# Projection and rotation of queries and keys: a new order of the small steps, and the remainder of the queries formed on TensorE

**Trace summary.** The page is one execution under the profiler, slowest core; times in us unless marked ns, Lnnn a source line. Parts: engine busy times, 40 slices in busy tenths (PEclk is TensorE's granted clock), DMA queues, the critical chain, the costliest instruction groups (busy, mean ns, idle before and its releaser), DMA issues. The chain is left out here.

```text
span 1996.9 us, 27934 instructions
## 1 busy us (share of the span) xinstructions
PE 1813.2 (91%) x10057; PEld 1372.8 (69%) x10085; DVE 1368.9 (69%) x2455; ACT 946.5 (47%) x1783; POOL 784.6 (39%) x669
## 2 busy tenths in 40 slices
PE   6688887899999999996999499999999999999997
PEld 3466665455555555552676399999899999999996
DVE  7488874566656565562699598677677777777774
ACT  4222221355565555553344322556466565656663
POOL 0344456666566666632000022333333343343332
PEclk9899998799999999998999699999999999999999
DMA  8354555543334343322786731779888888888884
GB/s 328 124 169 143 167 174 165 137 88 83 82 87 98 88 98 87 86 46 82 249 293 230 231 97 35 201 247 267 243 244 270 261 266 263 270 260 249 271 258 91
DMA packets 171969, 355.80 MB, mean 178 GB/s; under 512 B 22740, under 2 KB 75734, under 8 KB 160152
## 3 DMA queue, kind: packets, MB, share of 16 engines
q1 hardware_dynamic: 144696, 287.66, 45.1%
q0 software_dynamic: 25600, 57.70, 13.8%
q10 hardware_dynamic: 1536, 8.66, 1.1%
HBM read 248.06 MB, written 103.58 MB: 176 GB/s over the span
## 5 line engine op out<-in xcount | busy, mean ns | idle before, releaser
L780 DVE TENSOR_REDUCE c_mx<-c_unit 128x2 f32<-128x832 f32 x256 | 253.0, 1020 | 212.2 <-PE c_unit L942 211.8
L864 ACT ACTIVATE c_e<-c_ps 128x512 f32<-128x512 f32 x416 | 244.8, 602 | 239.1 <-PE c_ps L956 211.7
L1549 DVE TENSOR_TENSOR f_w_low<-f_raw,f_w_high 128x704 fp32r<-128x704 f32 x256 | 221.6, 912 | 58.1 <-ACT f_w_high L1678 58.1
L752 POOL TENSOR_TENSOR c_es<-c_e 128x512 f32<-128x512 f32 x128 | 163.9, 1301 | 167.5 <-ACT c_e L864 167.5
L114 POOL DMA_INDIRECT ahead_rows<-kv_scratch,ahead_rowidx x208 | 197.4, 949 | 58.6 <-issue 56.2
L1516 POOL DMA_INDIRECT out<-f_y,f_row_at x64 | 114.8, 1794 | 257.7 <-DMA out<-f_y,f_row_at 112.2
L1678 ACT CAST f_w_high<-f_raw 128x704 fp32r<-128x704 f32 x256 | 185.7, 784 | 55.6 <-PE f_up L1754 55.6
L956 PE MATMUL c_ps<-c_q,ahead_kt 104*128 104x512 f32 x384 | 170.6, 457 | 5.7 <-ACT c_e L864 3.4
L1501 POOL TENSOR_TENSOR f_xs_low<-f_xraw,f_xs_high 128x512 fp32r<-128x512 f32 x32 | 44.8, 1401 | 310.2 <-ACT f_xs_high L1670 288.2
L942 PE MATMUL c_unit<-ahead_kt,c_q 96*128 96x416 f32 x512 | 150.6, 379 | 12.9 <-DVE c_mx L780 9.1
L1698 ACT ACTIVATE f_silu<-f_up 128x352 f32<-128x352 f32 x128 | 59.4, 464 | 203.5 <-PE f_up L1754 203.5
(11 more groups left out here) (223 smaller groups left out, 4318.4 us busy)
## 6 DMA issues: line engine op xcount, KB each, us to landing
f_raw<-w SPq DMA_DIRECT2D x64, 1408.0 KB, 6.7
f_raw<-w SPq DMA_DIRECT2D x64, 512.0 KB, 7.4
kv_scratch<-b_kvrow SPq DMA_DIRECT2D x32, 512.0 KB, 3.2
c_q<-qh_scratch SPq DMA_DIRECT2D x64, 256.0 KB, 5.2
f_raw<-w SPq DMA_DIRECT2D x64, 192.0 KB, 8.8
a_x<-x SPq DMA_DIRECT2D x8, 1024.0 KB, 10.4
xnt_scratch<-a_xt ACTq DMA_DIRECT2D x8, 1024.0 KB, 6.7
b_x<-xnt_scratch SPq DMA_DIRECT2D x8, 1024.0 KB, 6.2
```

The costliest lines, as they stand in the source:

```text
L752: nc.gpsimd.tensor_tensor(es[:, u, j], e[:, u, j], e[:, u, 4 + j], ALU.add).then_inc(added, 1)
L780: nc.vector.tensor_reduce(mx[:, h, 2 * m:2 * m + 2, j], unit_of("scores", g, h, p)[:, :, 0:SLOTS], AX_X, ALU.max).then_inc(s1_read, 1)
L864: nc.scalar.activation(e[:, tt % 2, n], ps[at % 2][:], ACT.Exp, scale=SCALE).then_inc(exp_done, 1)
L1549: nc.vector.tensor_tensor(w13[1][:, at], raw13[:, r % 2, k], w13[0][:, at].bitcast(F32), ALU.subtract).then_inc(w13_low, 1)
```

**Timings so far.**

| | before |
|---|---|
| median of 3 runs | 1998.62 us (1998.19 to 2002.31) |
| profiled execution: its time, its span | 1998.68 us, 1996.9 us |
| granted PE clock, mean of the span | 0.966 |
| busy share of the span: PE, DVE, ACT, POOL | 91%, 69%, 47%, 39% |
| first and last product of queries and cosine (start) | 87.9 us, 333.4 us |
| 100 to 130 us: PE, DVE, ACT, POOL busy | 26.34, 26.24, 7.45, 14.35 of 30 us |
| 250 to 280 us: PE, DVE, ACT, POOL busy | 24.91, 25.12, 6.32, 14.10 of 30 us |
| 310 to 340 us: PE, DVE, ACT, POOL busy | 26.86, 13.40, 6.91, 21.38 of 30 us |
| granted PE clock in the same three stretches | 1.00, 0.94, 1.00 |

**Task.**

```python
q = (hidden_states @ Wq + bq).reshape(bsz, q_len, 16, 32)
k = (hidden_states @ Wk + bk).reshape(bsz, q_len, 8, 32)
v = (hidden_states @ Wv + bv).reshape(bsz, q_len, 8, 32)
...
q = q * cos + rotate_half(q) * sin
k = k * cos + rotate_half(k) * sin
...
_, idx = jax.lax.top_k(routing, 409)
```

**Change tried.** Six things change, all in the projection stage. DVE multiplies the keys as soon as they are projected, and ACT copies the values after that. POOL rotates tile n before it forms the low part of the keys of tile n - 1. PE transposes the queries of tile n - 2, and does so between the two halves of the projection of tile n. The low part of the queries is no longer a subtraction on DVE: PE multiplies the high part by minus the identity and adds it to the transposed queries in PSUM, and ACT copies what is left. The order of ACT's steps follows from that, and SP stores tile n - 2 where it stored tile n - 1.

```diff
@@ SP
-                if n:
-                    store(n - 1)
+                if n >= 2:
+                    store(n - 2)
...
@@ DVE
-                dve.wait_ge(v_copied, n + 1)
+                dve.wait_ge(kv_projected, n + 1)
                 for part, to in enumerate((qkc, qks)):
                     nc.vector.tensor_tensor(heads(to[:, u, D:QK]), heads(pkv[u][:, 0:D // 2]), table(part, KV_HEADS), ALU.mult).then_inc(k_multiplied, 1)
-
-            def low_q(n):
-                u = n % 2
-                dve.wait_ge(qh_done, n + 1)
-                if n >= 2:
-                    dve.wait_ge(q_stored[u], 32 * (n // 2))
-                nc.vector.tensor_tensor(ql[:, u], pt[u][:], qh[:, u].bitcast(F32), ALU.subtract).then_inc(ql_done, 1)
...
-                while done < upto - 1:
-                    rank(done)
-                    done += 1
-                if n:
-                    low_q(n - 1)
                 while done < upto:
                     rank(done)
                     done += 1
...
@@ ACT
             def copy_v(n):
                 u = n % 2
-                act.wait_ge(kv_projected, n + 1)
+                act.wait_ge(k_multiplied, 2 * n + 2)
...
+            def high_q(n):
+                u = n % 2
                 act.wait_ge(turned, n + 1)
                 if n >= 2:
                     act.wait_ge(q_stored[u], 32 * (n // 2))
                 nc.scalar.copy(qh[:, u], pt[u][:]).then_inc(qh_done, 1)
+            def low_q(n):
+                act.wait_ge(remainder, n + 1)
+                nc.scalar.copy(ql[:, n % 2], pt[n % 2][:]).then_inc(ql_done, 1)
...
             for n in range(TILES):
                 a, jj = divmod(n, PER)
+                if n >= 2:
+                    high_q(n - 2)
                 if a + 1 < HALVES:
                     for k in SPLIT_AT[jj]:
                         split(a + 1, k)
+                if n:
+                    high_k(n - 1)
+                if n >= 2:
+                    low_q(n - 2)
                 copy_v(n)
-                if n:
-                    finish(n - 1)
...
@@ POOL
+                rotate(n)
                 if n:
                     low_k(n - 1)
-                rotate(n)
...
@@ PE
-                        else:
-                            pe.wait_ge(k_multiplied, 2 * n - 2)
+                    else:
+                        pe.wait_ge(v_copied, n - 1)
...
-                    last = nc.tensor.transpose(pt[u][:, g * P:(g + 1) * P], rot[:, u, g * P:(g + 1) * P], ident[:])
+                    last = nc.tensor.matmul(pt[u][:, g * P:(g + 1) * P], rot[:, u, g * P:(g + 1) * P], ident[:], is_transpose=True, start=(g == 0), stop=(g == 3))
                 last.then_inc(turned, 1)
+            def subtract_high(n):
+                pe.wait_ge(qh_done, n + 1)
+                nc.tensor.matmul(pt[n % 2][:], minus[:], qh[:, n % 2], start=False, stop=True, skip_group_check=True).then_inc(remainder, 1)
...
             for n in range(TILES):
-                project(n)
-                if n:
-                    turn(n - 1)
+                project(n, 0)
+                if n >= 2:
+                    turn(n - 2)
+                project(n, 1)
+                if n >= 2:
+                    if n == 2:
+                        pe.wait_ge(minus_set, 1)
+                    subtract_high(n - 2)
...
+            turn(TILES - 2)
             turn(TILES - 1)
+            subtract_high(TILES - 2)
+            subtract_high(TILES - 1)
```

More of the change, by code:

```diff
@@ L317, in project_and_rank @@
         ql = sb("b_ql", [P, 2, HEADS * DH], F32R)
+        minus = sb("b_minus", [P, P], F32R)
         lg = sb("b_lg", [P, HALF])
@@ L340, in project_and_rank @@
         turned, qh_done, ql_done = sem("b_turned"), sem("b_qh_done"), sem("b_ql_done")
+        minus_set, remainder = sem("b_minus_set"), sem("b_remainder")
         kh_done, kl_done = sem("b_kh_done"), sem("b_kl_done")
@@ L387, in _ @@
                     sp.dma_start(late_at[:], at[ROWS:P]).then_inc(late_in, 16)
+            store(TILES - 2)
             store(TILES - 1)
@@ L469, in _ @@
                                               pk[0:DH, ahead.FULL * ROWS:(ahead.FULL + 1) * ROWS].rearrange("p (g j) -> p g j", j=4)[:, :, j]).then_inc(ahead.indexed, 1)
-            low_q(TILES - 1)
         @block.scalar
@@ L486, in copy_v, with high_k @@
                 nc.scalar.copy(kvrow[:, u, :, 3 * DH:], heads(pkv[u][:, D // 2:])).then_inc(v_copied, 1)
-            def finish(n):
+            def high_k(n):
                 u = n % 2
@@ L497, in finish @@
                 nc.scalar.copy(qh[:, u], pt[u][:]).then_inc(qh_done, 1)
+            def low_q(n):
+                act.wait_ge(remainder, n + 1)
+                nc.scalar.copy(ql[:, n % 2], pt[n % 2][:]).then_inc(ql_done, 1)
+            act.wait_ge(consts, 32)
+            nc.scalar.activation(minus[:], ident[:], ACT.Copy, scale=-1.0).then_inc(minus_set, 1)
             for k in range(KD):
@@ L505, in _ @@
                         split(a + 1, k)
+                if n:
+                    high_k(n - 1)
+                if n >= 2:
+                    low_q(n - 2)
                 copy_v(n)
-                if n:
-                    finish(n - 1)
-            finish(TILES - 1)
+            high_q(TILES - 2)
+            high_k(TILES - 1)
+            low_q(TILES - 2)
+            high_q(TILES - 1)
+            low_q(TILES - 1)
         @block.gpsimd
@@ L559, in _, with project @@
         def _(pe):
-            def project(n):
+            def project(n, part):
                 u = n % 2
@@ L563, in project @@
                 rows = slice(jj * P, (jj + 1) * P)
-                if jj == 0:
+                out, done = ((pq[u], q_projected), (pkv[u], kv_projected))[part]
+                if jj == 0 and part == 0:
                     pe.wait_ge(xl_done, KD * (a + 1))
[L566 to L569, removed]
-                        else:
-                            pe.wait_ge(k_multiplied, 2 * n - 2)
[L572 to L578, removed]
+                if n >= 2:
+                    if part == 0:
+                        pe.wait_ge(q_multiplied, 2 * n - 2)
+                    else:
+                        pe.wait_ge(v_copied, n - 1)
+                cols = slice(part * D, (part + 1) * D)
+                nc.tensor.matmul(out[:], ones[:], bias3[:, cols], start=True, stop=False)
+                for k in range(KD):
+                    nc.tensor.matmul(out[:], xh[:, a % 2, k, rows], wh[:, k, cols], start=False, stop=False)
+                    nc.tensor.matmul(out[:], xh[:, a % 2, k, rows], wl[:, k, cols], start=False, stop=False)
+                    last = nc.tensor.matmul(out[:], xl[:, a % 2, k, rows], wh[:, k, cols], start=False, stop=(k == KD - 1))
+                last.then_inc(done, 1)
             def turn(n):
```

**Forecast.** The prediction took the projection stage as bound by the PE-DVE round trip and DVE's ranking. Tiles 24 us less, merge 3 less, last tiles 1.5 more, end 1 more: some 24 us less, 1975 us, between 1963 and 1989.

**After the run.** New time over old: 0.9826, so faster.

The changed kernel takes 1960.53 us in the median of 4 runs (1958.36 to 1965.88), against 1998.40 us for the kernel before, measured beside it: ratio 0.9826, 95% interval 0.9807 to 0.9845. By the medians that is 38 us less, where 24 us were forecast; the two medians alone would give a ratio of 0.9810, and the ratio stated stands for 35 us less, its interval for 31 to 39. Its profiled execution took 1958.36 us with a span of 1956.6 us.

The account below looks back on a forecast made before the run.

Parts of the forecast that it names:

- The direction: Whole kernel: predicted faster with chance 0.92, the same 0.04, slower 0.04.
- DVE's wait for the value copy: Projection stage: DVE waits 40.7 us in all for ACT's copy before multiplying keys; the change takes this wait away.
- The floor: Projection stage: PE needs about 6.7 us a tile, 167 us for 25 tiles; DVE's floor is about as high.
- Two engines so nearly balanced lose something to each other: Tiles 0 to 25: PE and DVE lose to each other, so 7.1 us a tile, 178 us, 24 us less.
- What bound the stage: Projection stage: bound by PE and DVE waiting for each other in every tile and, in the first 24, by DVE's ranking.
- the half tile that the rotation was given: Projection stage: the rotation gets half a projection more before PE asks for it; PE's wait for it was 35.6 us.
- Low queries: Projection stage: the change takes the low queries, 21.2 us, off DVE.
- The way to the other side: Projection stage: PE waits for ACT's high part, 2 us a tile extra, 8.7 us a tile, kernel about 2014 us.
- Merge and last tiles: End of ranking onward: merge partly hidden by PE's lead, 3 us less; last six tiles grow 0.25 us each, 1.5 us.
- The end: End of the projection stage: one more exchange of PE and ACT adds about 1 us.

**Why the prediction was right in its direction and too cautious in its size.**

The main cause: DVE, which sets the pace of the projection stage while it ranks, lost a wait and an instruction. The wait is worth the larger part: DVE's keys stood behind ACT's copy of the values, the copy waited for the landing of stored key and value rows, and SP issued that store only behind the low queries, which DVE itself makes. With the keys put ahead of the copy alone the kernel took 1975.6 us instead of 1998.2, 22.6 us less. The instruction, the low queries, is worth the rest: with it put back on DVE the changed kernel took 1975.8 us instead of 1960.5, 15 us more. Together these are the 38 us that were measured. The traces give the split within the stage: tile 0 to tile 25 took 201.9 us before, 176.8 us with the keys first alone, and 165.4 us after the whole change, so 25.1 us go with the wait and 11.4 us with the instruction. The attention stage begins 34.1 us earlier; the other 4 of the 38 us lie behind it, in code that did not change, and are not explained; they may be chance, as the 95% interval of the gain reaches from 31 to 39 us.

- *The direction, and that DVE's wait for the value copy would go: right.* Before, DVE had waited 40.7 us in all for the copy; from tile 0 to tile 25 the stage now takes 165.4 us instead of 201.9.
- *The floor: right.* PE was reckoned to need 6.7 us a tile with the additional matmul; in the last tiles, where DVE waits for PE in each, the steps are 6.62 to 6.65 us. For 25 tiles 167 us were reckoned as the floor, and 165.4 were measured. DVE was reckoned to need about as much: its 20 steps of 6.36 us and four of 8.68 are 161.9 of the 165.4 us.
- *The step that failed: "Two engines so nearly balanced lose something to each other, so I take 7.1 us a tile."* They lose nothing to speak of. DVE's steps stood at 6.36 us on tiles of two ranking rounds and 8.68 us on tiles of three, 6.6 us a tile from tile 0 to tile 25, with one wait of 1.2 us for PE at its end. PE, whose buffers are doubled, loses a fraction of a microsecond of its lead on each short tile and wins it back on each long one: it starts a tile's keys 4.73 us ahead of DVE's product of the queries at tile 7, 3.23 us ahead at tile 12, and 5.27 us ahead at tile 13, behind a tile of three rounds. The 0.5 us a tile, 12.6 us in all, is most of the 14 us between the forecast of 1975 us and the measured 1960.5 us, and put the measured median 2.5 us below the range.
- *What bound the stage: half right.* The forecast named the round trip of PE, rotation and copy. But PE's wait for the rotation, 35.6 us, was for the larger part a consequence of late keys. When SP alone stored the rows of keys and values ahead of the queries, with every other engine in its old order, that wait fell to 15.8 us and the kernel to 1968.8 us (four runs from 1959.9 to 1974.3). And with the transposition put back to its old place in the changed kernel, it took 1960.6 us: the half tile that the rotation was given is worth nothing by itself. DVE's wait for the copy was read correctly as an amount, but not followed to what the copy waited for: the landing of a store, issued behind the low queries, which DVE makes behind a ranking round.
- *Low queries: the term was too large by itself.* The forecast took 21.2 us off DVE, the sum of the instruction's rows. The instruction shows 0.68 us, and 0.6 us from start to start; without it a tile is 0.47 us shorter (6.36 against 6.83 us), some 11 us in the 24 tiles with ranking.
- *The way to the other side, PE held up by ACT's high part for 2 us a tile and a kernel of 2014 us: did not come.* That wait is 1.2 us in the whole stage. The danger near by was another: with the copy ahead of the keys in the new order, the kernel took 2026.5 us, because ACT's low queries then stood within the store loop and one round of it took 8.14 us; there PE did wait for ACT's high part, 10.7 us in all.
- *Merge and last tiles:* 1.5 us less was forecast from tile 25 to tile 31, and 2.6 us less measured. *The end:* 1 us more forecast, 1.7 us measured.
- *Not seen:* the stage begins 3.4 us later. Making minus the identity is now ACT's first instruction, and it waits for the load of the identity, which SP issues behind others, so the first split of the inputs starts at 78.39 instead of 74.95 us. With the low queries back on DVE, and so no minus identity, the changed kernel has that split at 74.20 us and its first product of queries at 87.2 us. ACT's timeline, first of the kernel before and then of the one after:

```profile
74.95 2.18 ACT L479 CAST b_xh<-b_x 128x512 fp32r<-128x512 f32 x4 [8.13 <-DMA b_x<-xnt_scratch]
```

```profile
78.18 0.31 ACT L497 ACTIVATE b_minus<-ahead_ident 128x128 fp32r<-128x128 f32 x1 [10.80 <-DMA ahead_ident<-ident]
78.39 2.16 ACT L469 CAST b_xh<-b_x 128x512 fp32r<-128x512 f32 x4
```

Whether these 3.4 us also come back when minus the identity stays and the splits go first was not tried.

**What to carry to other kernels.**

Where an engine waits for a small copy, read what the copy itself waited for before its wait is priced: here it was the landing of a store, held up in an in-order queue behind a result that it does not need, and the order of three lines on SP alone took the kernel from 1998.2 to 1968.8 us. When two engines come out balanced and the buffers between them are doubled, the larger of the two sums may be the time, as it was here; a loss on top needs a row that shows it. And a change made of several reorderings is best judged part by part: two of the parts here, the later transposition and the earlier rotation, could each be undone at no cost, while undoing a third, the keys ahead of the copy, cost 66 us.

**What the runs showed of the hardware that was not expected.**

Taking an instruction off DVE saved less than its row shows, as the instruction behind it needs the result of the one ahead of it. With the low queries between two ranking rounds, the instruction that forms them follows the replacing step of a round after 0.60 us and the next maximum follows after 0.61 us; without them, the maximum starts 0.71 us after the replacing step whose result it needs. DVE's timelines, first of the changed kernel with the low queries put back and then of the kernel before, where two rounds follow directly:

```profile
206.19 0.68 DVE L408 MATCH_REPLACE8 b_lg<-b_best,b_lg 128x512 f32<-128x512 f32 x1
206.79 0.69 DVE L428 TENSOR_TENSOR b_ql<-b_pt,b_qh 128x512 fp32r<-128x512 f32 x1
207.40 0.69 DVE L404 MAX8 b_best<-b_lg 128x8 f32<-128x512 f32 x1
```

```profile
239.94 0.68 DVE L405 MATCH_REPLACE8 b_lg<-b_best,b_lg 128x512 f32<-128x512 f32 x1
240.65 0.69 DVE L401 MAX8 b_best<-b_lg 128x8 f32<-128x512 f32 x1
```

The saving is 0.60 + 0.61 - 0.71 = 0.50 us, near the 0.47 us measured a tile.
